# Second MLP layers of a vision-transformer kernel: float32 products replaced by three split fp32r products

## The edit

The GELU's output is split into `hT_high` (rounded to fp32r) and `hT_low` (the rest). ScalarE rounds chunks 0 to 3 with a Copy, VectorE rounds chunks 4 and 5, and VectorE subtracts for all six. The second layer's weights are split into a pair high and low, and the product becomes high*high + high*low + low*high. In the token MLP and last stages one matmul of 384 columns gives the first two and a second one of 192 columns adds the third; VectorE adds the two halves of the bank with one more addition a tile. In the patch stage the weights are stationary and the activations move, so that the output comes out by feature and the transposes behind it go: two stationary blocks, five matmuls of 512 columns a chunk. The order of VectorE's work changes: in the patch stage normalisation stands behind the splits, in the token MLP stage it moves to the start of the next turn, in the last stage it is interleaved with the splits; and GpSimd's `x2b` waits for `normed`. Raw weights of the patch stage are staged in buffers used later for other things.

```diff
+HRING = 3
+CAST_FROM = 4
...
+def split_pair(dve, raw, pair, steps, n=0):
+
+    dve.tensor_copy(pair[:, :, 0, :], raw).then_inc(steps, 1)
+    dve.wait_ge(steps, n + 1)
+    return dve.tensor_tensor(pair[:, :, 1, :], raw, pair[:, :, 0, :].bitcast(F32), ALU.subtract)
...
-        posb = mem.sb("posb", [P, DIM])
-        xn = mem.sb("xn", [P, TILES, DIM])
-        xg = mem.sb("xg", [P, TILES, DIM])
         x1 = mem.sb("x1", [P, TILES, DIM])
         xT = mem.sb("xT", [P, 3, GROUP], F32R)
-        hT = mem.sb("hT", [P, KM, GROUP])
-        y = mem.sb("y", [P, TILES, DIM])
+        hT = mem.sb("hT", [P, HRING, GROUP])
+        hT_high = mem.sb("hT_high", [P, KM, GROUP], F32R)
+        hT_low = mem.sb("hT_low", [P, KM, GROUP], F32R)
+        y_rest = mem.sb("y_rest", [P, GROUP])
+        ff2_rest = mem.sb("ff2_rest", [P, KM, 2, REST], F32R)
         yT = mem.sb("yT", [P, 3, GROUP], F32R)
         ps_patch = [mem.ps(f"ps_patch{i}") for i in range(2)]
...
                         wait(pe, weight_split, 1)
                         wait(pe, xt_ready, 2 * i)
                         for k in range(KM):
-
-                            if k < 2:
-                                wait(pe, y_ready, 2 * (i - 1))
-                            else:
-                                wait(pe, gelued, KM * (i - 1) + k - 1)
+                            wait(pe, gelued, KM * (i - 1) + k - 1)
                             packed_layer(pe, ps_h[k % 2][:, :], w["ff1_high"], w["ff1_low"], xT, span(k, P)).then_inc(hidden, 1)
-                        for t in range(TILES):
-
-                            wait(pe, y_copied, TILES * (i - 1) + t - 1)
-                            for k in range(KM):
-                                if t == 0:
-                                    wait(pe, gelued, KM * (i - 1) + k + 1)
-                                last = pe.matmul(ps_y[t % 2][:, 0:DIM], hT[:, k, span(t, P)], w["ff2"][:, k, :],
-                                                 start=(k == 0), stop=(k == KM - 1))
-                            last.then_inc(y_summed, 1)
-                        for t in range(TILES):
-                            wait(pe, y_copied, TILES * (i - 1) + t + 1)
+
+                        pe.wait_ge(ff2_split, 3)
+                        wait(pe, y_ready, 2 * (i - 1))
+                        pair = w["ff2_pair"]
+
+                        def low_products(k):
+                            wait(pe, h_low, KM * (i - 1) + k + 1)
                             for c in range(2):
-
-                                last = pe.transpose(ps_h[c][:, span(t, P)], y[:, t, feature_cols(c)], w["ident"][:, :])
-                        last.then_inc(y_turned, 1)
+                                cols = pair[:, k, 0, 0:P] if c == 0 else ff2_rest[:, k, :, :].rearrange("p a n -> p (a n)")
+                                last = pe.matmul(ps_y[c][:, :], cols, hT_low[:, k, :], start=False, stop=(k == KM - 1))
+                            return last
+
+                        for k in range(KM):
+                            pe.wait_ge(h_high, KM * (i - 1) + k + 1)
+                            for a in range(2):
+                                pe.matmul(ps_y[0][:, :], pair[:, k, a, 0:P], hT_high[:, k, :], start=(k == 0 and a == 0), stop=False)
+                            pe.matmul(ps_y[1][:, :], ff2_rest[:, k, :, :].rearrange("p a n -> p (a n)"), hT_high[:, k, :], start=(k == 0), stop=False)
+                            if k > 0:
+                                low_products(k - 1)
+                        low_products(KM - 1).then_inc(y_mm, 1)
 
                 sweep_pairs(pe, GROUPS, 1, turn)
...
                             wait(act, hidden, KM * (i - 1) + k + 1)
-                            act.activation(hT[:, k, :], ps_h[k % 2][:, :], ACT.Gelu_apprx_tanh,
+                            wait(act, h_low, KM * (i - 1) + k + 1 - HRING)
+                            act.activation(hT[:, k % HRING, :], ps_h[k % 2][:, :], ACT.Gelu_apprx_tanh,
                                            bias=w["ff1_b"][:, k:k + 1]).then_inc(gelued, 1)
-                        for t in range(TILES):
-                            wait(act, y_summed, TILES * (i - 1) + t + 1)
-
-                            wait(act, y_turned, i - 1)
-                            act.activation(y[:, t, :], ps_y[t % 2][:, 0:DIM], ACT.Copy).then_inc(y_copied, 1)
-                        for c in range(2):
-                            wait(act, y_turned, i)
-
-                            wait(act, y_stored, 32 * (i - 1))
-                            rows, at = (slice(0, P), 0) if c == 0 else (slice(REST, P), 2)
-                            act.activation(yT[rows, at, :], ps_h[c][rows, :], ACT.Identity,
-                                           bias=w["ff2_col"][rows, c:c + 1]).then_inc(y_high, 1)
+                            if k == 0:
+                                wait(act, y_mm, i - 1)
+                            if k < CAST_FROM:
+                                act.wait_ge(gelued, KM * (i - 1) + k + 1)
+                                act.activation(hT_high[:, k, :], hT[:, k % HRING, :], ACT.Copy).then_inc(h_high, 1)
+                        act.wait_ge(y_mm, i)
+                        wait(act, y_stored, 32 * (i - 1))
+                        act.activation(y_rest[REST:P, :], ps_y[1][0:REST, :], ACT.Identity,
+                                       bias=w["ff2_col"][0:REST, 1:2]).then_inc(rest_moved, 1)
+                        act.activation(yT[:, 0, :], ps_y[0][:, :], ACT.Identity, bias=w["ff2_col"][:, 0:1]).then_inc(y_high, 1)
+                        act.wait_ge(rest_summed, i)
+                        act.activation(yT[REST:P, 2, :], y_rest[REST:P, :], ACT.Copy).then_inc(y_high, 1)
                         wait(act, y_ready, 2 * i)
                         for a in range(2):
                             act.dma_start(y_dram[2 * (i - 1) + a], yT[:, :, span(a, PART)].bitcast(F32)).then_inc(y_stored, 16)
             def _(pool):
...
 
-                    wait(dve, normed, TILES * i)
+                    wait(dve, placed, TILES * i)
...
                         dve.tensor_scalar(vare[:, :], mv[:, :, 1], EPS, None, ALU.add).then_inc(varied, 1)
+                    if active(1):
+                        for k in range(KM):
+                            if k == CAST_FROM:
+                                wait(dve, y_mm, i - 1)
+                            if k >= CAST_FROM:
+                                dve.wait_ge(gelued, KM * (i - 1) + k + 1)
+                                dve.tensor_copy(hT_high[:, k, :], hT[:, k % HRING, :]).then_inc(h_high, 1)
+                            dve.wait_ge(h_high, KM * (i - 1) + k + 1)
+                            dve.tensor_tensor(hT_low[:, k, :], hT[:, k % HRING, :], hT_high[:, k, :].bitcast(F32),
+                                              ALU.subtract).then_inc(h_low, 1)
+                    if active(0):
                         wait(dve, rooted, i + 1)
-
-                        wait(dve, gained, TILES * i)
                         for t in range(TILES):
-                            dve.tensor_scalar(xn[:, t, :], xr[:, t, :], mv[:, t, 0:1], rstd[:, t:t + 1],
+                            dve.tensor_scalar(xr[:, t, :], xr[:, t, :], mv[:, t, 0:1], rstd[:, t:t + 1],
                                               ALU.subtract, ALU.mult).then_inc(normed, 1)
...
-                        split_weights(dve, w["ff1"], w["ff1_high"], w["ff1_low"], weight_step).then_inc(weight_split, 1)
+                        split_weights(dve, ff1_raw, w["ff1_high"], w["ff1_low"], weight_step).then_inc(weight_split, 1)
+                        for n, chunks in enumerate((slice(0, TILES), slice(TILES, KM))):
+                            split_pair(dve, ff2_raw[n], w["ff2_pair"][:, chunks, :, :], ff2_step, n).then_inc(ff2_split, 1)
+                        dve.wait_ge(ff2_split, 2)
+                        dve.tensor_copy(ff2_rest[:, :, :, :], w["ff2_pair"][:, :, :, P:DIM].bitcast(F32)).then_inc(ff2_split, 1)
                     if isinstance(i, int) and i == GROUPS:
                         dve.wait_ge(w["done"]["tok"], w["counts"]["tok"])
                         split_weights(dve, w["tok_qkv_raw"], w["tok_qkv_high"], w["tok_qkv_low"], tok_step).then_inc(tok_split, 1)
                     if active(1):
-                        for c in range(2):
-                            wait(dve, y_high, 2 * (i - 1) + c + 1)
-                            if c == 0:
-                                dve.scalar_tensor_tensor(yT[:, 1, :], ps_h[0][:, :], w["ff2_col"][:, 0:1], yT[:, 0, :].bitcast(F32),
-                                                         ALU.add, ALU.subtract).then_inc(y_ready, 1)
-                            else:
-                                dve.scalar_tensor_tensor(yT[0:REST, 2, :], ps_h[1][REST:P, :], w["ff2_col"][REST:P, 1:2],
-                                                         yT[REST:P, 2, :].bitcast(F32), ALU.add, ALU.subtract).then_inc(y_ready, 1)
```

(190 more changed lines are left out.)

3 lines of the change are left out of this document (removed).

## The computation

```python
xp = input.reshape(B, C, H // P, P, W // P, P)
x = jnp.einsum('bchpwq,dcpq->bhwd', xp, patch_w) + patch_b
x = _layernorm(x.reshape(B, -1, D), ln_g, ln_b)
x = x + _sinusoidal_pe(N, D)

def ff(y):                                   # 192 -> 768 -> 192
    return jax.nn.gelu(y @ ff1_w + ff1_b) @ ff2_w + ff2_b

identity = x
x = sparse_attn(ff(x)) + identity            # patch stage: ff; window stage: attention
x = ff(x) + x                                # token MLP stage
...
xf = _ln(h, ln2_g, ln2_b)                    # last stage
ff = _gelu(xf @ fc1_w.T + fc1_b) @ fc2_w.T + fc2_b
out = h + bits[:, :, 1:2] * ff
down = jnp.einsum('bnd,krd->bknr', out, lra_down)
up = jnp.einsum('bknr,kdr->bknd', down, lra_up)
out = out + jnp.einsum('bknd,bnk->bnd', up, sel)
```

## Baseline

| | before |
|---|---|
| time, median of 3 | 1231.83 us (1229.41 to 1232.21) |
| time of the profiled execution | 1229.33 us |
| its span in the trace | 1227.5 us |
| TensorE busy | 1128.2 us (92%) |
| VectorE busy | 702.7 us (57%) |
| ScalarE busy | 587.7 us (48%) |
| GpSimd busy | 407.0 us (33%) |
| patch stage, 0 to 215 us: TensorE, VectorE, ScalarE busy | 202.17, 72.35, 63.94 us |
| token MLP stage, 403 to 548 us | 136.45, 69.48, 57.91 us |
| last stage, 1040 to 1228 us | 180.33, 82.85, 55.98 us |
| mean granted TensorE clock | 0.94 |

### Its profile

How to read it: one execution, slowest core, us unless ns; L and a number is a source line. 1 busy time by engine, 2 the same in 40 slices (tenths; PEclk the granted TensorE clock), 3 DMA queues, 4 the chain that set the end, 5 groups by cost and what they waited for, 6 DMA issues and landing times. The chain is left out here.

```text
span 1227.5 us, 27895 instructions
## 1 busy us (share of the span) xinstructions
PE 1128.2 (92%) x10028; PEld 933.6 (76%) x10028; DVE 702.7 (57%) x1682; ACT 587.7 (48%) x1121; POOL 407.0 (33%) x581
## 2 busy tenths in 40 slices
PE   6999999699997999977999997789699997999997
PEld 6999998678885899954555555565588886989987
DVE  3332342068885464444999986656288883454542
ACT  0333323168874444433666665545378873233231
POOL 2122111147775111122544542211177772011010
PEclk8999999689999999987999999778699998999999
DMA  9723312113331111111111112554223322132231
GB/s 255 221 91 114 129 64 77 39 42 90 106 91 54 39 46 45 38 39 26 37 29 38 34 24 60 162 160 133 77 75 99 106 61 72 41 93 65 52 80 40
DMA packets 107894, 96.55 MB, mean 79 GB/s; under 512 B 21014, under 2 KB 101465, under 8 KB 106778
## 3 DMA queue, kind: packets, MB, share of 16 engines
q1 hardware_dynamic: 101402, 89.02, 25.2%
q10 hardware_dynamic: 6400, 6.29, 1.5%
HBM read 54.26 MB, written 34.73 MB: 73 GB/s over the span
## 5 line engine op out<-in xcount | busy, mean ns | idle before, releaser
L1193 POOL TENSOR_TENSOR cos_probs<-cos_probs,cos_rtotal 128x384 f32<-128x384 f32 x64 | 53.2, 832 | 80.2 <-DVE cos_rtotal L1233 79.5
L212 PE MATMUL patch_ps_patch<-front_patch_w,patch_raw 128*128 128x192 f32 x384 | 67.4, 334 | 9.9 <-DMA patch_raw<-in_patches 9.6
L212 PEld LDWEIGHTS patch_ps_patch<-front_patch_w,patch_raw 128*128 128x128 f32 x384 | 64.1, 195 | 10.9 <-DMA patch_raw<-in_patches 7.0
L212 PE MATMUL last_ps_f<-weights_fc,last_hT 128*128 128x192 f32 x384 | 67.0, 328 | 0.8 <-ACT last_hT L1878 0.8
L1379 ACT ACTIVATE mlp_hT<-mlp_ps_h,weights_ff_b 128x512 f32<-128x512 f32 x48 | 33.1, 689 | 67.9 <-PE mlp_ps_h L245 67.9
L212 PEld LDWEIGHTS last_ps_f<-weights_fc,last_hT 128*128 128x128 f32 x384 | 62.2, 190 | 2.6 <-ACT last_hT L1878 1.7
L212 PE MATMUL mlp_ps_f<-weights_ff,mlp_hT 128*128 128x192 f32 x384 | 63.9, 327 | 0.0
L429 PE MATMUL patch_ps_y<-weights_ff,patch_hT 128*128 128x192 f32 x384 | 63.7, 326 | 0.0
L543 DVE SCALAR_TENSOR_TENSOR patch_yT<-patch_ps_h,front_ff_col,patch_yT 128x512 fp32r<-128x512 f32 x8 | 6.0, 751 | 100.5 <-ACT patch_yT L465 100.5
L429 PEld LDWEIGHTS patch_ps_y<-weights_ff,patch_hT 128*128 128x128 f32 x384 | 62.8, 190 | 0.7
L212 PEld LDWEIGHTS mlp_ps_f<-weights_ff,mlp_hT 128*128 128x128 f32 x384 | 62.2, 190 | 0.3 <-ACT mlp_hT L1379 0.2
(11 more groups left out here) (275 smaller groups left out, 3113.1 us busy)
## 6 DMA issues: line engine op xcount, KB each, us to landing
patch_raw<-in_patches SPq DMA_DIRECT2D x8, 1536.0 KB, 7.4
scratch_y<-patch_yT ACTq DMA_DIRECT2D x16, 384.0 KB, 3.1
weights_part_xs<-scratch_y SPq DMA_DIRECT2D x16, 384.0 KB, 3.6
scratch_zn<-router_znT SPq DMA_DIRECT2D x16, 384.0 KB, 3.3
weights_part_xs<-scratch_zn SPq DMA_DIRECT2D x16, 384.0 KB, 3.5
ffn_res<-scratch_zb SPq DMA_DIRECT2D x16, 200.0 KB, 2.9
scratch_x<-patch_x SPq DMA_DIRECT2D x8, 384.0 KB, 3.0
tok_res<-scratch_x SPq DMA_DIRECT2D x16, 192.0 KB, 2.8
```

Of the source, the lines that this page charges most:

```text
L212: last = pe.matmul(out, a, b, start=(n == 0), stop=(n == len(lhs) - 1))
L1193: pool.tensor_tensor(probs[:, ring, :, :], probs[:, ring, :, :], rtotal[:, ring % 2, :].unsqueeze(2).to_broadcast([P, HH, SEQ]), ALU.mult) ...
```

## Measured

The edit cost 2.2% of the run time.

| | before | changed |
|---|---|---|
| time, median | 1232.02 us (4 runs, 1229.41 to 1232.64) | 1258.79 us (4 runs, 1256.15 to 1259.58) |
| ratio | 1 | 1.0218, 95% interval 1.0197 to 1.0239 |
| span of the profiled execution | 1227.5 us | 1257.0 us |
| mean granted TensorE clock | 0.94 | 0.92 |

What follows compares the result with a forecast made beforehand. TensorE was taken to bound the three MLP stages. 1231.8 - 8 (patch) + 9 (token MLP) + 2 (last) gave about 1235 us; the forecast was 1234 us, range 1218 to 1247.

Steps and rivals of the forecast that it cites:

- The patch stage, forecast 8 us shorter: Patch stage: thirty rounded matmuls take 7.0 us against 8.67, saving 1.4 us a group, 11 us in eight; net -8 us.
- ScalarE's copies: Patch stage: ScalarE's extra copies should hold the hidden layer back by 0.3 us.
- the splitting of the weights: Patch stage: splitting the new weights on VectorE at the start gives back 2 to 3 us.
- The last stage, forecast 2 us longer: Last stage: VectorE's subtractions and casts cause 1.3 us of waiting against 1.1 us saved, plus closing adds; +2 us.
- The price of a pair of rounded matmuls: Token MLP stage: 384 plus 192 rounded columns cost 0.26 to 0.29 us; 24 pairs save about 1.1 us a group.
- The token MLP stage, forecast 9 us longer: Token MLP stage: later x2b delays the next x2 load; +1.5 us net in six groups, 2 us more behind folding.
- the price of TensorE's wait: Token MLP stage: TensorE waits some 2.4 us a group for x2, and 2 us more behind the folding of gains.
- The wait, through x2b's end: Token MLP stage: x2b ends near 7.4 us after group start instead of 4.5; the next x2 lands 3.3 us later.
- The one rival that the forecast spelled out: All three MLP stages: x2 lands in time, subtractions keep up, 1.1 to 1.4 us saved a group, 1206 us; faster 0.33.

## Looking back

### Why the prediction was wrong: the right chain, priced at a quarter of what it cost

The forecast was 1234 us, 0.2% more than before, within 1218 to 1247 us, with slower as the likeliest outcome; measured were 1258.79 us, 2.18% more than before and above the range.

**The patch stage, forecast 8 us shorter, was 8.6 us shorter.** The step said that 30 rounded matmuls of 512 columns at 0.230 us replace 24 float32 matmuls and eight transposes. They took 6.89 us a group instead of 8.67. The hidden layer became 0.24 us longer (7.37 us for 7.13), where 0.3 us had been forecast for ScalarE's copies, and the first hidden layer began 2.1 us later, where the splitting of the weights had been put at 2 to 3 us.

**The last stage, forecast 2 us longer, was 2.7 us longer.** The step said that VectorE's six subtractions and two casts delay the second layer's first tile by about as much as the cheaper matmuls save. The sum fits better than its terms: 1.3 us of waiting a group had been forecast, and TensorE waited 4.2 us in all groups together for the rounded and the low parts, and 1.7 us for the closing additions; its hidden layer was some 0.3 us longer a group (7.38 us for 7.05), for which the forecast had no term. Stages without a changed line differ by up to 2.3 us between the two executions, so that 2.7 us alone prove little; but the four other kernels with the changed last stage took 202.9 to 204.7 us in it, against 201.0 us before.

**The price of a pair of rounded matmuls was right.** 384 and 192 columns together were put at 0.26 to 0.29 us and took 0.288 us, against 0.33 us for the float32 matmul they replace. In the token MLP stage that saved 0.78 us a group at full clock, less than the 1.1 us forecast.

**The token MLP stage, forecast 9 us longer, was 32.8 us longer (181.0 us for 148.2), and this is where the forecast failed.** Its mechanism was right. GpSimd's x2b (x2 plus the second layer's bias) waits for VectorE's normalisation, the load of the next x2 waits for x2b, and TensorE waits for the load. With that one wait of x2b taken away the kernel took 1224.07 us, 0.9957 of the kernel before on the same chip, where the changed kernel stands at 1.0218. With the wait kept and x2 given a buffer of its own, so that its load stood behind nothing but its transposes, it took 1224.62 us (0.9956). With the entire stage as it was before, and the patch and last stages as changed, it took 1220.55 us (0.9918). So the main cause of the loss is the load of x2 queued behind a late x2b; it carries 2.6% of the time, 32 us. VectorE's additional 42 us of work in the stage do not: they were all there in the kernel with its own buffer, whose stage took 150.2 us.

The step that failed is the price of TensorE's wait. The forecast had 2.4 us a group and 2 us for the turns in which VectorE also folds gains into the last stage's weights, 16 us in six groups, and nothing behind it. (It also took the saving of 1.1 us off 2.4 us as +1.5; the difference is 1.3.) Measured were 25.0 us of waiting in six turns and 9.4 us of low clock behind them. So two terms of that chain were mis-sized:

1. *The wait, through x2b's end.* The forecast let x2b end 7.4 us after the group begins and TensorE wait 2.4 us. In its new place x2b lay on VectorE's subtractions and took 3.36 us instead of 1.84; in one turn it ended 8.1 us after the group's beginning (at 464.86, with the hidden layer from 456.72). TensorE's wait was 3.2 to 3.4 us in four turns and 5.6 and 6.0 us in the two with folding of gains, where x2b took 4.2 us and started later: 4.2 us on average. With VectorE's subtractions held back until x2b was done, x2b took 1.84 us again, in one turn ended 6.6 us after the group's beginning with a wait of 1.7 us behind it, and the kernel took 1235.34 us (1.004 of before): with the clock that it saved, taking the overlap away was worth 22 us. So the forecast lay between an x2b without overlap and the one that came. Before, x2b had overlapped with the normalisation, and there the price fell on VectorE: one of the four normalisations of a turn took 1.8 to 1.9 us instead of 0.37, on which nothing waited. The Trainium skill, page "SBUF — State Buffer", section "Who interferes with whom", states: "A DVE instruction with two SBUF inputs contends with a GpSimd instruction that reads SBUF", and that issue order decides who blocks. The trace agrees that the two contend: the subtraction reads hT and hT_high from SBUF, x2b began at 461.50 while a run of three of them lasted until 463.16, and ended 1.70 us after that, about its own 1.84 us; the subtraction begun at 463.35 lasted 2.06 us until 465.41, 0.55 us past x2b's end and less than its own 0.69 us. Who began first does not explain all of it: the second and the third of the three subtractions began after x2b (at 461.87 and some 0.6 us later) and took 0.69 us each all the same.
2. *The clock.* The forecast had no term for it. After 3.2 us without work TensorE's next 2 us ran at a granted clock of 0.50 (1.2 GHz), and the way from the x2 transposes to the next hidden layer took 9.35 us, against 7.81 us in the kernel without that wait of x2b, with the clock at 1.00. In the five turns between the second and the last transposes that followed a wait it took 9.77, 9.66, 9.35, 9.11 and 10.53 us: 1.3 to 2.7 us a turn on top of the wait, 9.4 us together. In the kernel whose subtractions were held back the clock stayed at 1.00 after three waits of 1.7 to 2.0 us, and fell to 0.50 after one of 2.0 us and after those of 2.9 and 3.6 us. The Trainium skill, page "TensorE: Matmul & The Clock Gate", section "HAM oscillation — how this bites in real kernels", tells of a kernel whose waits for DMA each cost a restart at the low clock; the 0.50 behind the wait here agrees.

The turns add up. From the second to the last transposes of x2, 401.17 to 532.27 us, six turns took 131.1 us, where before they took 100.1 us, so 31.0 us more: 25.0 us of waiting, 9.4 us of low clock, less six times 0.78 us that the cheaper second layer saves at full clock (8.59 against 7.81 us), plus six times 0.11 us by which the hidden layer takes longer (7.25 against 7.14 us). That gives 30.4 us.

The stage had little to win even without the wait. With x2b's wait taken away a turn without folding of gains took 16.3 to 16.5 us, against 16.6 us with the float32 second layer, but the first turns took up to 18.0 us, and the whole stage 149.4 us against 147.6 with the stage as before; the kernels took 1224.07 and 1220.55 us.

The one rival that the forecast spelled out, that x2 lands in time after all, was on the wrong side; for a wait that grows it had no case, only the 13 us up to the upper bound of 1247. The load's slack was 0.1 us before, so that every further microsecond by which x2b ended later became waiting.

### What to carry to other kernels

When a wait is added to an engine off the critical path (here GpSimd's wait for the normalisation), follow what that engine releases to the next load, and price the instruction beside those that run at the same time there, not at its old duration: here x2b went from 1.84 to 3.36 us because VectorE's two-input subtractions were running. A wait of TensorE that repeats each turn has to be priced with the clock behind it: waits of 3.2 to 6.0 us cost 1.3 to 2.7 us more each, and of four waits of 1.7 to 2.0 us one did. And a buffer that is both loaded for the critical engine and read by a side engine is the place to cut: a second buffer gave back 32 us without making GpSimd's or VectorE's instructions faster.

### What the runs showed of the hardware that was not expected

A VectorE subtraction with both inputs in SBUF and GpSimd's addition did not share the time when they met: one of them was longer by about what the other still had to do. A subtraction of 0.69 us took 2.06 us under x2b, and x2b of 1.84 us took 3.36 us. It was held up by three subtractions in a row, two of which began after it, and by four in a row it took 4.25 us. The granted clock after a wait of TensorE was not set by the wait's length alone in these runs: 0.50 after 3.2 us, still 1.00 after 1.7 us, and in two turns of one kernel with waits of 2.0 us each it stayed at 1.00 in one and fell to 0.50 in the other.
